# Attention of a language-model tower: the row minimum replaced by a bound, scores and projections in 64-column halves

## The chip, the core and the metric

The kernel runs on one core of a Trainium2 chip. The metric is the device time of one execution in microseconds (us). Before the change it is 3953.49 us, the median of 3 runs (3953.35 to 3955.45).

## The reference, cut to what matters

The kernel computes a two-layer tower: embedding, a recurrent (RWKV) block, a small integer pipeline, then an attention block and a mixture of experts. The change touches only attention. There the input has 8 batches of 1024 tokens with 128 channels, and 8 heads of 16 channels. It is recursive:

```python
def _attn_level(x, w_qkv, b_qkv):
    qkv = (x @ w_qkv + b_qkv).reshape(B, T, 3, H, hd)        # 8, 1024, 3, 8, 16
    q, k, v = ...
    scores = jnp.einsum('bhtd,bhsd->bhts', q, k) * D ** (-0.5)
    attn = jax.nn.softmax(scores, axis=-1)
    entropy = jnp.mean(-jnp.sum(attn * jnp.log(attn), axis=-1) / max_ent)
    out = jnp.einsum('bhts,bhsd->bhtd', attn, v)
    return (out, entropy)

def _fractal(x, w_qkv, b_qkv, depth):
    out, entropy = _attn_level(x, w_qkv, b_qkv)
    if depth < MAX_DEPTH:
        gate = (entropy < ENTROPY_THRESHOLD).astype(x.dtype)
        deeper = _fractal(out, w_qkv, b_qkv, depth + 1)
        return out + gate * deeper
    return out
```

If one attention weight is so small that it becomes 0, its logarithm makes the entropy NaN, the comparison is false and the gate is 0. So besides the softmax the kernel must know whether any weight of a level underflows. For a level that feeds a gate of 0 nothing deeper is computed. With the given inputs two levels run.

## The kernel before, in words

All line numbers are those of the profile. The kernel is hand-scheduled: each engine has its own program, and semaphores order them. `stage_attention` is one of six stages. Its loop over levels (`each_level`) runs a body when the flag `active` is set.

**Slots.** A level is 32 slots: 8 batches times 4 pairs of heads (`PAIRS`). Each slot has 16 steps: 2 halves of 512 queries times 8 tiles of 128 keys. TensorE (`slot` under `block.tensor`) does in step i, in this order:
- `scores_T` (L1125): transposed scores of step i+1, two matmuls (one for each head of the pair), 99 rows by 128 keys, 512 queries, bf16, into `scoreT`. Three of the 99 rows add the negated row maximum.
- `unit` (L1111): one tile of 128 queries times 1024 keys of untransposed scores for the pair two slots ahead, two matmuls of 512 columns, into one of two buffers of `score`. It waits until VectorE has freed the unit two before.
- `products` (L1131): fp32 products of exponentiated scores with `v_aug` (64 columns: values, ones, keys), head 0 onto output partitions 0 to 63 and head 1 onto 64 to 127, into `psV`. Each fp32 matmul leaves two records.
- the uses of the one spare PSUM bank `misc`, in the order that `uses_at` writes out: transposes of the output (p1 at step 0, o0 at step 10), query and key projections of one pair three slots ahead (qa, qb; L1102, 64 output partitions), the transposed maxima (m, step 7, L1118), and in slot 1 of each batch the transposes of the next batch's input (x0, x1) and eight projections by token (t0 to t7, L1098).

**ScalarE** exponentiates scoreT into `pt` (L1049, two in a step), copies psV out (`copy_out`, L1039), and copies projections and their first bf16 part (L1030, L1035). The exp of a slot's step 0 waits for all products of the slot before.

**VectorE** (`steps`) reduces each unit of scores over its 1024 keys (`reduce_unit`): the row maximum `mx` (L861), and, as long as no underflow has been found, the row minimum `mn` (L860). `look_for_zero` compares them for the first partition and writes `seek`, on which each slot branches between a program with and one without the minimum. In step 0 come `half_done` (division by the row sums, entropy terms) and `split_max` (the maximum in three bf16 parts). At a level's end (L992 to L1010) it sums entropy and underflows and sets `active`.

**GpSimd** (POOL) splits the fp32 projections of each pair into three bf16 parts (`split`, L780 to L783), copies values, and adds outputs. **SyncE** (SP) writes these parts to DRAM (L732) and reads them back in twelve transfers for each pair, replicated (L739, L740); it also sends the maxima (L746). A pair's units can't start before its twelve transfers have landed.

```python
def reduce_unit(r, i, count, with_min):
    dve.wait_ge(score_full, count)
    if with_min:
        dve.tensor_reduce(mn[:, r, i:i + 1], score[:, i % 2, :, :], AX.XY, ALU.min)
    dve.tensor_reduce(mx[:, r, i:i + 1], score[:, i % 2, :, :], AX.XY, ALU.max).then_inc(score_free, 1)
```

Of the kernel before, what the change touches and what calls it, by code (L numbers as in the profile page):

```python
# [13 lines left out]
P = 128  # L14
# [537 lines left out]
LN_LEAST = -87.33654475055310  # L552
# [8 lines left out]
V_AT, ONE_AT, K_AT = 0, HD, 2 * HD  # L561

LN_ZERO = LN_LEAST - 1.0
BEGIN = 1

FIRST_USES = ["x0", "x1", "q0a", "q0b", "t0", "t1", "t2", "t3", "q1a", "q1b", "t4", "t5", "t6", "t7", "q2a", "q2b", "m0"]


FIRST_AT = {0: "t4", 1: "t5", 2: "t6", 3: "t7", 8: "q2a", 10: "q2b"}


def uses_at(s, i):
# [9 lines left out]
    if s < SLOTS - PAIRS + 1 and i in q_at:  # L584
        uses += [("qa", "qb")[q_at.index(i)]]
    if s < SLOTS - 1 and i == 7:
        uses += ["m"]
    if p == 1 and not last and i >= STEPS - TPB:
        uses += [f"t{i - (STEPS - TPB)}"]
# [11 lines left out]
def stage_attention(nc, io, X_tok, ACC, ident, ident_bf, parts_dram):  # L601
    with ExitStack() as ctx:
# [7 lines left out]
        b_qk = sb("b_qk", [4 * HD, PAIRS])  # L610
# [6 lines left out]
        qk32 = sb("qk32", [4 * HD, SEQ])  # L617
        rest = sb("rest", [4 * HD, SEQ])
        parts = sb("parts", [4 * HD, SPLITS, SEQ], BF16)
# [5 lines left out]
        oT = sb("oT", [P, 2, HALF])  # L625
        mx = sb("mx", [P, PAIRS, 2 * TPB])
        mn = sb("mn", [P, PAIRS, 2 * TPB])
# [7 lines left out]
        all_max = sb("all_max", [P, SLOTS, 2 * TPB])  # L635
        all_min = sb("all_min", [P, SLOTS, 2 * TPB])
        all_z = sb("all_z", [P, SLOTS, 2 * TPB])
        all_dot = sb("all_dot", [P, SLOTS, 2 * TPB])
        span = sb("span", [1, 2 * TPB])
# [32 lines left out]
        sums_ready = sem("sums_ready")  # L672

        N_QK = 2 * len(PRODUCTS)
        N_M = SPLITS

# [27 lines left out]
        def with_proj(s):  # L704
            return s + 3 < SLOTS
# [7 lines left out]
        with nc.Block() as block:  # L713
            @block.sync
            def _(sp):
# [8 lines left out]
                def send_parts(r, count, before=None):  # L724


                    count, out_count = sp.to_reg(count), sp.to_reg(count * 16)
                    if before is not None:
                        for h in range(2):
                            wait_apart(sp, qk_in[(r - 1) % PAIRS][h], before, consts_in)  # L730
                    sp.wait_ge(parts_ready, count)
                    sp.dma_start(parts_dram, parts[:, :, :]).then_inc(parts_out, 16)  # L732
                    sp.wait_ge(parts_out, out_count)
                    of = parts_dram.rearrange("(a c) s n -> a s c n", c=HD)
# [14 lines left out]
                def slot(s, level):  # L749
                    g = level * SLOTS + s  # L750
                    if with_max(s):
                        send_max((s + 1) % PAIRS, use(level, s, "m") + 1)
                    if with_proj(s):

                        wait_apart(sp, pv_done, g * STEPS + BEGIN, consts_in)
                        send_parts((s + 3) % PAIRS, g + 4, fill(level, s + 2) * (16 * N_QK))

                def body(level):
                    for r in range(3):
                        if r == 0:  # L760
                            sp.wait_ge(pv_done, level * (SLOTS * STEPS) + BEGIN)
                        send_parts(r, level * SLOTS + r + 1, None if r == 0 else (level * BATCH + 1) * (16 * N_QK))
# [6 lines left out]
            def _(pool):  # L769
# [7 lines left out]
                def split(count):  # L777
# [3 lines left out]
                    pool.tensor_tensor(rest[:, :], qk32[:, :], parts[:, 0, :], ALU.subtract)  # L781
                    pool.drain()
                    pool.tensor_tensor(parts[:, 2, :], rest[:, :], parts[:, 1, :], ALU.subtract).then_inc(parts_ready, 1)  # L783
# [17 lines left out]

                def slot(s, level):
                    b, p = divmod(s, PAIRS)
                    last = b == BATCH - 1
                    if p == 0:

                        wait_apart(pool, misc_free, use(level, s, "qa") + BEGIN, preset)
# [9 lines left out]
                    if with_proj(s):  # L817
                        split(level * SLOTS + s + 4)
# [6 lines left out]
                def body(level):  # L825
                    stage(level, 0)
                    for r in range(3):
                        if r == 2:
                            wait_apart(pool, misc_free, first_use(level, "t7") + 1 + BEGIN, preset)
                            values(0)  # L830
                            values(1)
                        split(level * SLOTS + r + 1)
                    each_slot(level, slot)
# [4 lines left out]
            def _(dve):  # L838
                dve.memset(active[:, :], 1).then_inc(active_set, 1)
                dve.memset(mn[:, :, :], 0.0).then_inc(misc_free, BEGIN)  # L840
# [5 lines left out]
                for r in range(PAIRS):  # L846
                    last = dve.memset(v_aug[r][:, :, :, ONE_AT:ONE_AT + 1], 1.0)
# [15 lines left out]
                def look_for_zero(r):  # L863


                    dve.tensor_tensor(span[0:1, :], mn[0:1, r, :], mx[0:1, r, :], ALU.subtract)
                    dve.drain()
                    dve.tensor_scalar(span[0:1, :], span[0:1, :], SCALE, LN_ZERO, ALU.mult, ALU.is_ge)
                    dve.drain()
                    dve.tensor_reduce(seek[:, :], span[0:1, :], AX.X, ALU.min)  # L870
# [993 lines left out]
```

## Time and profile before

| | |
|---|---|
| median of 3 runs | 3953.49 us |
| profiled execution, its own time | 3950.96 us |
| its span, first to last instruction | 3949.2 us |
| mean granted TensorE clock | 0.871 |
| level 1, first product matmul to the end | 757.8 to 2108.4 us |
| level 2, the same | 2214.8 to 3387.3 us |
| DMA over the span | 35 GB/s |

An instruction row has its engine (PE is TensorE, PEld its weight loads, DVE VectorE, ACT ScalarE, SPq the transfers that SyncE issues), its line, the tile written and those read, and the shapes. Matmuls are pipelined and their ends are modelled, so distances between starts tell more of TensorE than durations do.

### The profile page before, as it was taken

What the parts mean: (1) busy time and instruction counts of PE and PEld (TensorE: products, weight loads), DVE (VectorE), ACT (ScalarE), POOL (GpSimd) and SP (SyncE); (2) the same over time, 40 slices, a digit from 0 to 9 for tenths busy, and PEclk for the clock granted to TensorE, in tenths of its full rate; (3) what the DMA queues carried; (4) which work ended last, traced back from release to release, by engine and by line L of the source; (5) the groups of instructions that cost most, each with busy time, mean ns of one, the idle gap of its engine ahead of it and who ended that gap; (6) DMA issues with size and microseconds to landing.
All of it is one profiled execution on the core that took longest, in us unless ns stands there. A gap on an engine that the chain in (4) does not pass through costs nothing. (4 is left out here: it accounts for less than half of the span.)

```text
span 3949.2 us, 43947 instructions
## 1 busy us (share of the span) xinstructions
PE 2973.8 (75%) x11349; PEld 980.5 (25%) x11349; DVE 2949.1 (75%) x5125; ACT 1634.1 (41%) x2787; POOL 1056.9 (27%) x932
## 2 busy tenths in 40 slices
PE   2544534688888888898886899999999999555352
PEld 1222221122222222222221222222222222233131
DVE  6888984999999999999983766666666665388324
ACT  1422321244444454444453355555555555433110
POOL 4434322111211121122111122122122121055563
PEclk7766766699999999999997799999999999777576
DMA  1400000010010011001100011110110110000235
GB/s 40 161 5 11 5 0 22 27 30 25 25 35 27 25 29 31 27 25 31 32 13 24 26 37 29 33 37 26 37 35 27 37 32 19 5 23 9 63 99 156
DMA packets 138464, 136.71 MB, mean 35 GB/s; under 512 B 40059, under 2 KB 104601, under 8 KB 138176
## 3 DMA queue, kind: packets, MB, share of 16 engines
q1 hardware_dynamic: 127936, 122.28, 11.1%
q0 software_dynamic: 10240, 11.25, 1.0%
q8 instruction: 100, 1.64, 0.2%
q14 instruction: 188, 1.54, 0.1%
HBM read 79.44 MB, written 63.05 MB: 36 GB/s over the span
## 5 line engine op out<-in xcount | busy, mean ns | idle before, releaser
L1049 ACT ACTIVATE s_pt<-s_scoreT 128x512 f32<-128x512 f32 x2048 | 1107.7, 593 | 961.7 <-PE s_scoreT L1125 776.1
L861 DVE TENSOR_REDUCE s_mx<-s_score 128x1 f32<-128x1024 f32 x1024 | 1242.8, 1218 | 317.8 <-PE s_score L1111 313.6
L1131 PE MATMUL s_psV<-s_pt,s_v_aug 128*64 128x512 f32 x4096 | 1119.8, 625 | 0.5
L1111 PE MATMUL s_score<-s_ka,s_qa 96*128 96x512 bf16 x2048 | 642.0, 396 | 156.2 <-DVE s_mx L861 135.6
L1125 PE MATMUL s_scoreT<-s_qa,s_ka 99*128 99x512 bf16 x2048 | 623.8, 386 | 68.3 <-ACT s_pt L1049 68.3
L860 DVE TENSOR_REDUCE s_mn<-s_score 128x1 f32<-128x1024 f32 x528 | 641.0, 1214 | 42.2 <-PE s_score L1111 36.8
L780 POOL TENSOR_TENSOR s_parts<-s_qk,s_parts 64x1024 bf16<-64x1024 f32 x64 | 135.8, 2121 | 1312.0 <-ACT s_parts L1035 1312.0
L1125 PEld LDWEIGHTS s_scoreT<-s_qa,s_ka 99*128 99x128 bf16 x2048 | 137.1, 98 | 731.5 <-ACT s_pt L1049 549.6
L1131 PEld LDWEIGHTS s_psV<-s_pt,s_v_aug 128*64 128x64 f32 x4096 | 203.9, 135 | 439.7 <-issue 412.7
L1111 PEld LDWEIGHTS s_score<-s_ka,s_qa 96*128 96x128 bf16 x2048 | 183.6, 99 | 487.4 <-DVE s_mx L861 282.7
L1030 ACT ACTIVATE s_qk<-s_misc,s_b_qk 64x512 f32<-64x512 f32 x128 | 87.3, 682 | 338.4 <-PE s_misc L1102 338.4
L798 POOL COPY s_v_aug<-s_qkv 128x256 f32<-128x256 f32 x64 | 25.4, 397 | 647.8 <-DVE X_tok L908 614.3
L1102 PE MATMUL s_misc<-s_xT,s_w_qk 128*64 128x512 f32 x256 | 153.8, 687 | 7.2 <-ACT s_qk L1030 3.1
L1374 POOL DMA_INDIRECT slot_x<-s_rows,s_slot_b x128 | 128.0, 1000 | 114.8 <-DVE s_slot_b L1492 75.5
L1687 POOL DMA_INDIRECT pair_y<-s_ye,s_xe x128 | 125.1, 977 | 73.7 <-issue 38.5
L433 ACT ACTIVATE s_hB<-s_psB,s_vecs 128x1024 f32<-128x1024 f32 x8 | 9.6, 1206 | 314.7 <-PE s_psB L472 314.7
L783 POOL TENSOR_TENSOR s_parts<-s_rest,s_parts 64x1024 bf16<-64x1024 f32 x64 | 135.8, 2122 | 9.7 <-issue 1.0
L1098 PE MATMUL s_misc<-s_w_tm,s_xT 128*128 128x384 f32 x256 | 130.2, 594 | 10.1 <-DVE s_qkv L894 6.8
L781 POOL TENSOR_TENSOR s_rest<-s_qk,s_parts 64x1024 f32<-64x1024 f32 x64 | 135.7, 2120 | 0.0
L1742 DVE TENSOR_TENSOR s_gT<-s_sg,s_psH 128x256 f32<-128x256 f32 x32 | 13.5, 421 | 157.2 <-ACT s_sg L1732 157.2
L894 DVE TENSOR_TENSOR s_qkv<-s_misc,s_b_tm 128x384 f32<-128x384 f32 x128 | 70.5, 550 | 73.6 <-PE s_misc L1098 73.6
L472 PE MATMUL s_psB<-ident,s_fk 128*128 128x128 f32 x64 | 15.8, 428 | 142.0 <-DVE s_fk L279 142.0
(240 smaller groups left out, 3105.0 us busy)
## 6 DMA issues: line engine op xcount, KB each, us to landing
parts_dram<-s_parts SPq DMA_DIRECT2D x64, 384.0 KB, 3.5
s_ka<-parts_dram SPq DMA_DIRECT2D x128, 96.0 KB
s_qa<-parts_dram SPq DMA_DIRECT2D x128, 96.0 KB
slot_x<-s_empty SPq DMA_DIRECT2D x16, 516.0 KB, 7.0
s_xe<-slot_x SPq DMA_DIRECT2D x32, 258.0 KB, 2.8
pair_y<-s_empty SPq DMA_DIRECT2D x16, 512.0 KB, 6.9
s_ka<-parts_dram SPq DMA_DIRECT2D x128, 64.0 KB
s_qa<-parts_dram SPq DMA_DIRECT2D x128, 64.0 KB
```

What stands on the lines that cost most here:

```text
L780: pool.tensor_tensor(parts[:, 1, :], qk32[:, :], parts[:, 0, :], ALU.subtract)
L781: pool.tensor_tensor(rest[:, :], qk32[:, :], parts[:, 0, :], ALU.subtract)
L783: pool.tensor_tensor(parts[:, 2, :], rest[:, :], parts[:, 1, :], ALU.subtract).then_inc(parts_ready, 1)
L860: dve.tensor_reduce(mn[:, r, i:i + 1], score[:, i % 2, :, :], AX.XY, ALU.min)
L861: dve.tensor_reduce(mx[:, r, i:i + 1], score[:, i % 2, :, :], AX.XY, ALU.max).then_inc(score_free, 1)
L1049: act.activation(pt[:, h, i % 2, :], scoreT[:, h, :], ACT.Exp, scale=SCALE).then_inc(exp_done, 1)
L1098: pe.matmul(misc[:, 0:3 * D], xT[:, bass.ts(j, P)], w_tm[:, :], start=True, stop=True).then_inc(misc_full, 1)
L1102: pe.matmul(misc[0:4 * HD, :], w_qk[:, p, :], xT[:, bass.ts(half, HALF)], start=True, stop=True).then_inc(misc_full, 1)
L1111: last = pe.matmul(score[:, i % 2, half, :], qa[r][0:KROWS, h, bass.ts(t, P)], ka[r][0:KROWS, h, bass.ts(half, HALF)], start=True, stop=True)
L1125: pe.matmul(scoreT[:, h, :], ka[p][:, h, bass.ts(t, P)], qa[p][:, h, bass.ts(th, HALF)], start=True, stop=True).then_inc(scoreT_full, 1)
L1131: last = pe.matmul(psV[h * VW:(h + 1) * VW, :], v_aug[p][:, t, h, :], pt[:, h, i % 2, :], start=(t == 0), stop=(t == TPB - 1))
L1374: pool.indirect_dma_start(out=slot_x, out_offset=bass.IndirectOffsetOnAxis(ap=slot_b[:, k, j:j + 1], axis=0), in_=rows[k][:, j, :], in_off ...
```

## The change

- The minimum pass, `mn`, `look_for_zero`, `all_min` and `all_max` go. The maximum is reduced in 32 groups of 32 keys (`mg`), then over the groups (`join_groups`), and ScalarE exponentiates the gaps of the groups to the row's maximum (`raise_gaps`, step 2).
- A certificate takes their place: `bound_lows` (step 5) works out for each row a bound on how low a score may lie before its weight underflows, and compares it with the norm of the query times the largest norm of a key. POOL supplies the squares. Four one-column transposes (`turn_cert`, use c, step 9) bring the result onto one partition, and `judge_lows` sets `fail`. Only where the certificate fails and no zero was found yet, the slot runs `lowest` on the exponentiated tiles and `find_zeros` twice.
- The slot's branch now comes two steps before the slot (`LEAD`).
- `unit`, `scores_T`, `project_tm` and `project_qk` issue each product as two matmuls of 64 stationary columns, onto output partitions 0 to 63 and 64 to 127.
- `project_qk` projects two pairs at once, in slots 1 and 2 of a batch only (`projected_at`); split, store and ScalarE's copies work on 128 partitions. SyncE stores once for two pairs; in slot 1 it sends the maxima and stores before it loads, in the others it loads first.
- `scores_T` waits for the two exps of a step one by one.
- At a level's end five operations on 512 elements go, and a small copy comes.

```diff
-                def reduce_unit(r, i, count, with_min):
+                def reduce_unit(r, i, count):
                     dve.wait_ge(score_full, count)
-                    if with_min:
-                        dve.tensor_reduce(mn[:, r, i:i + 1], score[:, i % 2, :, :], AX.XY, ALU.min)
-                    dve.tensor_reduce(mx[:, r, i:i + 1], score[:, i % 2, :, :], AX.XY, ALU.max).then_inc(score_free, 1)
...
+                    dve.tensor_reduce(mg[:, i, :], score[:, i % 2, :, :].rearrange("p b n -> p (b n)").rearrange("p (g n) -> p g n", g=GROUPS),
+                                      AX.X, ALU.max).then_inc(score_free, 1)
+
+                def join_groups(r):
+                    dve.drain()
+                    dve.tensor_reduce(mx[:, r, :], mg[:, :, :], AX.X, ALU.max)
+                    dve.drain()
+                    dve.tensor_tensor(gap[:, :, :], mg[:, :, :],
+                                      mx[:, r, :].rearrange("p (n o) -> p n o", o=1).broadcast_to([P, 2 * TPB, GROUPS]),
+                                      ALU.subtract).then_inc(gap_ready, 1)
+                    dve.drain()
+
+                def bound_lows(r, number):
+                    dve.wait_ge(sq_ready, number + 1)
+                    dve.tensor_reduce(norms[:, :, :, :], sq[:, :, :, :, :], AX.X, ALU.add).then_inc(sq_free, 1)
+                    dve.wait_ge(gap_done, number + 1)
+                    dve.tensor_reduce(zb[:, :], gap[:, :, :], AX.X, ALU.add)
+                    dve.tensor_scalar(room[:, :, :].rearrange("p h t -> p (h t)"), mx[:, r, :], -SCALE, LN_ROOM, ALU.mult, ALU.add)
+                    dve.drain()
+                    dve.tensor_scalar(zn[:, :], zb[:, :], 1.0 / NEAR, -NEAR_LESS, ALU.mult, ALU.add)
+                    dve.drain()
+                    dve.scalar_tensor_tensor(out=zb[:, :], in0=zb[:, :], scalar=1.0 / FAR, in1=zn[:, :], op0=ALU.mult, op1=ALU.min)
+                    dve.drain()
...
+                    dve.reciprocal(rq[:, :, :], rq[:, :, :])
+                    dve.scalar_tensor_tensor(out=room[:, :, :], in0=room[:, :, :], scalar=0.0, in1=room[:, :, :],
+                                             op0=ALU.max, op1=ALU.mult)
+                    dve.drain()
+                    dve.tensor_tensor(room[:, :, :], room[:, :, :], rq[:, :, :], ALU.mult)
+                    dve.drain()
+                    dve.tensor_reduce(cert[:, 2:4], room[:, :, :], AX.X, ALU.min, negate=True).then_inc(cert_ready, 1)
+
+                def judge_lows(count):
+                    dve.wait_ge(misc_full, count)
+                    dve.tensor_reduce(worst[:, :], misc[0:1, :].rearrange("p (k n) -> p k n", k=4), AX.X, ALU.max).then_inc(misc_free, 1)
+                    dve.drain()
...
+                    dve.tensor_scalar(fail[:, :], fail[:, :], 0.0, None, ALU.is_gt)
+                    dve.drain()
...
+                def lowest(i, count):
+                    dve.wait_ge(exp_done, count * 2 + BEGIN)
+                    tile = pt[:, :, i % 2, :]
+                    if i % TPB == 0:
+                        dve.tensor_copy(low[:, :, :], tile).then_inc(pt_read, 1)
+                    elif i % TPB < TPB - 1:
+                        dve.tensor_tensor(low[:, :, :], low[:, :, :], tile, ALU.min).then_inc(pt_read, 1)
...
-                def project_qk(p, half, count):
+                def project_qk(n, half, count):
                     pe.wait_ge(misc_free, count + BEGIN)
-                    pe.matmul(misc[0:4 * HD, :], w_qk[:, p, :], xT[:, bass.ts(half, HALF)], start=True,
-                              stop=True).then_inc(misc_full, 1)
+                    u = n % 2
+                    for c in range(2):
+                        last = pe.matmul(misc[c * TILE:(c + 1) * TILE, :], w_qk[:, 2 * u + c, :], xT[:, bass.ts(half, HALF)],
+                                         start=True, stop=True)
+                    last.then_inc(misc_full, 1)
...
                     for half in range(2):
-                        last = pe.matmul(score[:, i % 2, half, :], qa[r][0:KROWS, h, bass.ts(t, P)],
-                                         ka[r][0:KROWS, h, bass.ts(half, HALF)], start=True, stop=True)
+                        for c in range(2):
+                            last = pe.matmul(score[c * TILE:(c + 1) * TILE, i % 2, half, :], qa[r][0:KROWS, h, bass.ts(2 * t + c, TILE)],
+                                             ka[r][0:KROWS, h, bass.ts(half, HALF)], start=True, stop=True)
                     last.then_inc(score_full, 1)
...
-                def scores_T(p, i):
+                def scores_T(p, i, done=None):
                     th, t = i // TPB, i % TPB
                     for h in range(2):
-                        pe.matmul(scoreT[:, h, :], ka[p][:, h, bass.ts(t, P)], qa[p][:, h, bass.ts(th, HALF)],
-                                  start=True, stop=True).then_inc(scoreT_full, 1)
+                        if done is not None:
+                            pe.wait_ge(exp_done, done * 2 + h + 1 + BEGIN)
+                        for c in range(2):
+                            last = pe.matmul(scoreT[c * TILE:(c + 1) * TILE, h, :], ka[p][:, h, bass.ts(2 * t + c, TILE)],
+                                             qa[p][:, h, bass.ts(th, HALF)], start=True, stop=True)
+                        last.then_inc(scoreT_full, 1)
```

## Rows read from the trace of the kernel before

**Rows 1.** The page: busy time, share of the span and instructions of each engine.

```profile
PE 2973.8 (75%) x11349; PEld 980.5 (25%) x11349; DVE 2949.1 (75%) x5125; ACT 1634.1 (41%) x2787; POOL 1056.9 (27%) x932
```

**Rows 2.** Windows: levels 1, 2, two slots. Columns: us, busy (count) PE, PEld, DVE, ACT, POOL, clock.

```profile
757.80:2108.40 1350.60, 1197.43 (x4593) 317.59 (x4593) 1248.48 (x1763) 657.13 (x1213) 242.07 (x208) 0.97 0.10 27
2214.80:3387.30 1172.50, 1133.39 (x4592) 328.61 (x4593) 729.81 (x1193) 656.83 (x1213) 241.95 (x208) 1.00 0.11 31
...
2664.99:2700.73 35.74, 34.47 (x142) 9.72 (x141) 23.26 (x37) 20.61 (x40) 10.22 (x11) 1.00 0.12 35
2700.73:2743.44 42.71, 41.63 (x167) 13.53 (x166) 27.34 (x45) 21.60 (x42) 7.06 (x4) 1.00 0.11 29
```

**Rows 3.** The page: costliest groups. Columns: count | busy us, mean ns | idle before, releaser.

```profile
L1049 ACT ACTIVATE s_pt<-s_scoreT 128x512 f32<-128x512 f32 x2048 | 1107.7, 593 | 961.7 <-PE s_scoreT L1125 776.1
L861 DVE TENSOR_REDUCE s_mx<-s_score 128x1 f32<-128x1024 f32 x1024 | 1242.8, 1218 | 317.8 <-PE s_score L1111 313.6
...
L860 DVE TENSOR_REDUCE s_mn<-s_score 128x1 f32<-128x1024 f32 x528 | 641.0, 1214 | 42.2 <-PE s_score L1111 36.8
...
L1131 PEld LDWEIGHTS s_psV<-s_pt,s_v_aug 128*64 128x64 f32 x4096 | 203.9, 135 | 439.7 <-issue 412.7
```

**Rows 4.** Timeline, TensorE in level 2. Columns: start us, us from first start to end.

```profile
2600.79 1.08 PE L1131 MATMUL s_psV<-s_pt,s_v_aug 128*64 128x512 f32 x4
2601.70 1.02 PE L1102 MATMUL s_misc<-s_xT,s_w_qk 128*64 128x512 f32 x2
...
2606.61 0.60 PE L1125 MATMUL s_scoreT<-s_qa,s_ka 99*128 99x512 bf16 x2
2607.05 0.60 PE L1111 MATMUL s_score<-s_ka,s_qa 96*128 96x512 bf16 x2
2607.58 1.08 PE L1131 MATMUL s_psV<-s_pt,s_v_aug 128*64 128x512 f32 x4
2608.59 0.61 PE L1125 MATMUL s_scoreT<-s_qa,s_ka 99*128 99x512 bf16 x2
```

**Rows 5.** Timeline of the experts' stage, and the window of 16 of its matmuls.

```profile
3718.81 1.49 PEld L1707 LDWEIGHTS s_psH<-s_xeT,s_w 128*64 128x64 f32 x16 [0.49 <-ACT s_xeT L1729]
3718.81 1.95 PE L1707 MATMUL s_psH<-s_xeT,s_w 128*64 128x256 f32 x16 [0.25 <-ACT s_xeT L1729]
...
3719.00:3720.30 1.30, 1.30 (x14) 0.87 (x13) 1.00 0.13 50
```

**Rows 6.** Timeline, TensorE over a slot's end in level 2.

```profile
2590.19 1.08 PE L1131 MATMUL s_psV<-s_pt,s_v_aug 128*64 128x512 f32 x4
...
2592.54 0.61 PE L1125 MATMUL s_scoreT<-s_qa,s_ka 99*128 99x512 bf16 x2 [0.43 <-ACT s_pt L1049]
...
2593.51 1.08 PE L1131 MATMUL s_psV<-s_pt,s_v_aug 128*64 128x512 f32 x4
2594.52 0.66 PE L1139 MATMUL s_misc<-ident,s_oT 128*128 128x128 f32 x4
2595.01 0.60 PE L1125 MATMUL s_scoreT<-s_qa,s_ka 99*128 99x512 bf16 x2
```

**Rows 7.** Timeline, VectorE after the same slot's end: half_done, split_max, three reductions.

```profile
2595.21 0.21 DVE L902 RECIPROCAL s_rz<-s_misc 128x8 f32<-128x8 f32 x1 [0.37 <-PE s_misc L1139]
...
2597.12 0.17 DVE L876 TENSOR_SCALAR s_mparts<-s_mx 128x16 bf16<-128x16 f32 x1
2597.37 0.25 DVE L878 SCALAR_TENSOR_TENSOR s_mrest<-s_mx,s_mparts 128x16 f32<-128x16 f32 x1
...
2598.62 3.50 DVE L861 TENSOR_REDUCE s_mx<-s_score 128x1 f32<-128x1024 f32 x3 [0.15 <-issue]
```

**Rows 8.** Timeline, VectorE at the end of level 1: one of five removed.

```profile
2117.18 0.69 DVE L1003 TENSOR_REDUCE s_sums<-s_all_min 128x1 f32<-128x512 f32 x1
```

**Rows 9.** Timeline, SyncE: the last of slot 1's twelve loads.

```profile
2584.65 0.41 SPq L740 DMA_DIRECT2D s_qa<-parts_dram  x1
```

**Rows 10.** Timeline, VectorE: the first reduction ahead of level 2.

```profile
2152.65 1.23 DVE L860 TENSOR_REDUCE s_mn<-s_score 128x1 f32<-128x1024 f32 x1 [11.07 <-PE s_score L1111]
```

More of the change, by code:

```diff
@@ L1 @@
+import math
 from contextlib import ExitStack
@@ L625, in stage_attention @@
         oT = sb("oT", [P, 2, HALF])
+        mg = sb("mg", [P, 2 * TPB, GROUPS])
+        gap = sb("gap", [P, 2 * TPB, GROUPS])
+        zb = sb("zb", [P, 2 * TPB])
+        zn = sb("zn", [P, 2 * TPB])
         mx = sb("mx", [P, PAIRS, 2 * TPB])
-        mn = sb("mn", [P, PAIRS, 2 * TPB])
+        sq = sb("sq", [P, 2, TPB, 2, HD])
+        norms = sb("norms", [P, 2, TPB, 2])
+        room = sb("room", [P, 2, TPB])
+        rq = sb("rq", [P, 2, TPB])
+        cert = sb("cert", [P, 4])
+        worst = sb("worst", [1, 4])
+        fails = sb("fails", [1, 2])
+        fail = sb("fail", [1, 1])
+        found = sb("found", [1, 1])
+        seen = sb("seen", [P, 1])
+        seen_now = sb("seen_now", [P, 2])
+        low = sb("low", [P, 2, HALF])
+        tick = sb("tick", [1, 1])
         mrest = sb("mrest", [P, 2 * TPB])
@@ L816, in slot @@
                         values(1)
-                    if with_proj(s):
-                        split(level * SLOTS + s + 4)
+                    start = projected_at(s)
+                    if start is not None:
+                        split(level * PROJECTIONS + (start // 2 + 1))
                     if s > 0:
@@ L826, in body @@
                     stage(level, 0)
[L827 to L832, printed above, removed]
+                    for n in range(2):
+                        split(level * PROJECTIONS + (n + 1))
+                    wait_apart(pool, misc_free, first_use(level, "t7") + 1 + BEGIN, preset)
+                    for v in range(2):
+                        values(v)
+                    squares(0, level * SLOTS)
                     each_slot(level, slot)
@@ new lines, in step, with share @@
+                    if i == 0 and with_max(s):
+                        split_max((p + 1) % PAIRS, s + 1)
+                    if i == 5 and with_max(s):
+                        bound_lows((p + 1) % PAIRS, g + 1)
+                def share(s, level, with_min):
+                    g = level * SLOTS + s
+                    if not with_min:
+                        dve.memset(tick[:, :], 0.0).then_inc(pt_read, STEPS)
+                    if s > 0:
+                        for i in range(STEPS - LEAD, STEPS):
+                            step(s - 1, i, level)
+                    for i in range(STEPS):
+                        if with_min:
+                            lowest(i, g * STEPS + i + 1)
+                        if i < STEPS - LEAD or s == SLOTS - 1:
+                            step(s, i, level)
@@ L967, in body @@
+                    with dve.Else():
+                        share(s, level, False)
                 def body(level):
```

296 lines of the change are left out of this document (191 added, 105 removed).

## The prediction, made before the changed kernel was run

> **What bounds the kernel now.** I began with the page's busy shares [rows 1]: TensorE and VectorE are both at 75%, which names no limit. So I cut the span at the first product matmul of each level [rows 2]. Two levels of attention run: 1350.6 us and 1172.5 us, 64% of the span. In the first VectorE is busy for 1248 of 1351 us (92%), in the second TensorE for 1133 of 1173 (97%). The groups by line [rows 3] say why: the min pass runs 528 times, that is all 512 units of level 1 and the 16 units of level 2's first pair; the max pass runs 1024 times. In level 2 the kernel has found a zero and skips the min. So level 1 is bound by two reductions a unit, level 2 by TensorE, at 35.74 us for three slots and 42.71 for the fourth of a batch [rows 2], 149.93 together.
>
> **TensorE's step.** In level 2 [rows 4] an undisturbed step goes 2606.61, 2607.05, 2607.58, 2608.59: scoreT pair 0.44, score pair 0.53, four product records 1.01, sum 1.98. A 512-column bf16 matmul streams 0.216 (0.44 for two), so two score matmuls that cost 0.53 hold 0.09 of change from full width to 64 columns. Four product records that are followed by another 64-column matmul take 0.91 (2600.79 to 2601.70); followed by a full-width one 1.01: 0.10 for changing back. 0.91 is 0.48 + 0.43, so another 0.05 goes into the first records after the change. With every matmul in 64-column halves, and the two halves side by side, a step is 4 x 0.216 + 2 x 0.427 = 1.72 us: **0.26 saved**.
>
> Are halves free? The nearest row is the experts' [rows 5]: 16 records of 256 fp32 columns onto 64 output partitions, each with its own 64-column load, in 1.95 us. They start in pairs; 1.95 less the last record's 0.41 is 1.54 over 7 pairs, 0.22 a pair, which is 256 fp32 columns at 2 cycles, 2.4 GHz (granted clock 1.00 there). That is the cadence wanted, with all loads hidden. It isn't bf16; that doubt stands below.
>
> **Sum per slot**, from the 35.74 us of an ordinary slot of level 2 and the 42.71 of the one that stages the next batch [rows 2]:
> - Fifteen steps x 0.26 = 3.9. Step 15 (2590.19 to 2593.51, 3.32) waits for ScalarE, 0.43 idle [rows 6]; there 0.05 + 0.09 of changes go and the first scoreT no longer waits for the second exp (0.22): 0.36. Together -4.26.
> - Query/key projection: a half is two records 0.43 apart (1.02 less the last one's 0.59 [rows 4]), 0.85. Now two pairs go at once, in slots 1 and 2 of four only: slots 0 and 3 lose 2 x 0.85 = 1.70, slots 1 and 2 nothing.
> - Transposes stay full width, 0.49 for four [rows 6], and need both changes for themselves: +0.19 each, two a slot, four in slot 1. Eight token projections in slot 1 become halves: -0.10 each.
> - The certificate's four one-column transposes: at least 4 x 0.053 of streaming (0.2), at most twice the 0.49 of the output transposes; I take 0.5, as they too change width.
> - VectorE. Of the chunks that come between two reductions only what exceeds its slack stops TensorE. A reduction can start 0.64 after its unit's first matmul and takes 1.22, and a unit waits for the one two before: slack 2 x 1.72 - 0.64 - 1.22 - 0.12 = 1.46 us. Back-to-back reductions come every 1.14 (3.50 for three [rows 7]), so each later step gives back 0.58. A 512-element operation is 0.69 [rows 8], about 0.61 in a row of them; a small dependent one 0.25 (2597.12 to 2597.37 [rows 7]). **bound_lows** (step 5) is two of the first, nine dependent small ones: 3.4 us. It makes reduction 6 late by 3.4 - 0.5 = 2.9, TensorE by 2.9 - 1.46 = **1.45**. **judge_lows** with the choice is 0.6 + 4 x 0.25 = 1.6 at step 9, when all but about nothing of the lateness is gone: 1.1 late, hidden. **join_groups** (1.4, after step 15) lies in the gap of step 15, but what follows, half_done and split_max (2595.21 to 2598.62, 3.41, less 0.3 for the copies removed), then reaches over the slack by 0.25; in slot 2 the projection takes that up, in slot 1 the longer steps take up some 0.6 of the 1.45.
> - ScalarE: 2 x 0.593 a step [rows 3] against 1.72; its extra exp (0.6) at step 2 is hidden. POOL: a split of 6.5 us for two pairs instead of one, and the squares, hidden. SyncE: the store is twice as large, in every other slot. Now the last load of slot 1 is issued at 2584.65, 8.9 us before the slot ends at 2593.51 [rows 9]; a slot some 3 us shorter and a store of perhaps 2 us more leave about 4. If that cover went, each microsecond would cost 14 in all.
>
> Slots 0 and 3: 35.74 - 4.26 - 1.70 + 0.38 + 0.5 + 1.7 = 32.4. Slot 2: 35.74 - 4.26 + 0.38 + 0.5 + 1.45 = 33.8. Slot 1: 42.71 - 4.26 + 0.76 - 0.8 + 0.5 + 0.8 = 39.7. **Batch 138.2**, 11.7 less; seven of them, and some 12 for the last one, which stages nothing, -94: level 2 takes 1078.
>
> Level 1 becomes the same if the certificate holds in it: 1350.6 - 1078 = **-272**. This depends on data: I put the reference's own queries and keys of its first level through the formula of the change (room/|q| against the largest |k|, both with the scale). It passes in all 32 slots; the tightest has 2.19 against 2.17. In level 2 it fails in all (5.4 against 0), so its first slot runs the new search: 16 more passes over 128x1024 (1.14 + a drain, 20 us) and twice find_zeros, twelve 512-element operations and small ones (10 us each), on top of 29.1 us of VectorE's own: 69 instead of 32.4, **+36**; there a zero is found and the rest is as summed.
>
> Around: ahead of level 2 the units of two pairs run from the first reduction at 2152.65 to 2214.80 [rows 10, 2], VectorE-bound. 16 min passes go (-18), join, bound_lows, judge (7 to 8, their waits included) and a slower first store (1) come: -9. Ahead of level 1, 32 min passes go: -27. At each level's end five 512-element operations go and one small copy comes [rows 8]: -3 each, -6.
>
> Total -94 - 272 + 36 - 9 - 27 - 6 = -372. The profiled execution took 3950.96 (its span 3949.2): 3579. The median of the runs is 2.5 above it: about **3581 us**, forecast 3580.
>
> **Rivals.**
> 1. *The halves expose their weight loads.* A 64-column load is 135 ns [rows 3]. If each of the four pairs of a step waited for it, x = 0.135 costs 3968 pairs x 0.135 = 536, less some 100 of VectorE stalls that a longer step takes in: **4016, slower**. It decides from x = 0.12 on. Rows 5 speak against it, and so do the loads of the products; for it, that none of them is bf16. With about a third of it exposed, 0.05: 3580 + 200 - 65 = 3715. The Trainium skill bears on this: TensorEngine Tiling (Restrictions) says that column tiling disables fast weight load, and TensorE: Matmul & The Clock Gate (LDWEIGHTS) prices a load at columns / 1.2 GHz, and lets it overlap a running matmul only in another row group. By that a step would be at least 1.72 + 4 x 0.053 = 1.93 (an estimate from that page). Rows 5 don't agree: there 16 loads begin together with the matmuls of the same rows of the array and end before them, and the cadence is that of streaming alone. So 1.72 stays. Chance of 0.05 or so 0.13, of the slower case 0.05.
> 2. *VectorE becomes the bound.* Its sum in an ordinary slot is 16 x 1.14 + 10.9 = 29.1 of 32.4 us (join 1.4, half_done and split_max 3.1, bound_lows 3.4, judge 1.6, mT 0.2, the other half_done 1.2). If the max with 32 results is slower than with one, or the small operations take 0.33 as some do, a batch is 142 to 143: **3650**. For it: the chain of small operations is uncosted by any one row. Chance 0.18.
> 3. *VectorE's additions hide.* Then no stall, 4.6 us a batch less: **3505**. The ends of bound_lows on which nothing waits would have to be shorter than I have them. Chance 0.12.
> 4. *The change doesn't do what it says:* the certificate fails in level 1, by rounding at 2.17 against 2.19 and onwards; VectorE's slot would be 69 us in level 1, 32 x 36 more: 4730, slower. One slot alone would be +36. Chance 0.02.
>
> **How the numbers follow.** Forecast 0.50, the others 0.13, 0.05, 0.18, 0.12, 0.02. From 3495 (stalls gone, a little more) to 3700 (VectorE bound, or a third of the 0.05-case) lie 0.8. A measurement can tell about 0.2%, 8 us. All faster cases are far beyond it: faster 0.92, within 0.2% 0.01, slower 0.07.
>
> **What would show it.** No L860; the max reduction on 32 groups near 1.22 us; steps of 1.72 at rest in both levels, at a granted clock of 1.00; batches of about 138 us in both; step 6 or 7 of a slot at about 3.2, behind bound_lows; the search in one slot only, level 2's first. Wrong if undisturbed steps are 1.9 or more (rival 1), if VectorE is over 92% busy in both levels (2), if the search runs in level 1 (4).

## The result and the profile after

The changed kernel takes **3782.8 us** (median of 4 runs, 3779.02 to 3785.49) against 3953.42 beside it: ratio 0.9567, 95% interval 0.9551 to 0.9584. It is 171 us faster, where 373 were forecast (3953 to 3580); 3783 lies 83 us above the range and 203 above the forecast. First the page: busy time by engine, the groups (count | busy us, mean ns | idle before, releaser) and the two queues that load instructions.

```profile
PE 2742.7 (72%) x15957; PEld 1175.5 (31%) x15957; DVE 2789.1 (74%) x5701; ACT 1586.7 (42%) x2723; POOL 941.3 (25%) x964
...
q8 instruction: 140, 2.29, 0.3%
q14 instruction: 282, 2.31, 0.2%
...
L920 DVE TENSOR_REDUCE s_mg<-s_score 128x32 f32<-128x1024 f32 x1024 | 1225.5, 1220 | 199.3 <-PE s_score L1291 166.7
L1323 PE MATMUL s_psV<-s_pt,s_v_aug 128*64 128x512 f32 x4096 | 1075.9, 605 | 11.9 <-ACT s_oT L1202 11.5
L1291 PE MATMUL s_score<-s_ka,s_qa 96*64 96x512 bf16 x4096 | 654.6, 401 | 194.3 <-DVE s_mg L920 180.8
...
L1316 PEld LDWEIGHTS s_scoreT<-s_qa,s_ka 99*64 99x64 bf16 x4096 | 219.7, 110 | 631.8 <-ACT s_pt L1218 455.9
...
L1114 DVE MEMSET s_tick<- 1x1 f32 x63 | 3.7, 59 | 136.5 <-issue 136.5
```

The min pass is gone (no L860, [rows 3]), the max with 32 group results costs 1220 ns where it cost 1218. Two rows are new as limits: TensorE waits 180.8 us for VectorE (`s_mg`, L920), and VectorE stands idle for 136.5 us ahead of L1114, the first instruction of a slot's program. The windows of both levels, of slots 2 and 3 of one batch, and of level 2's first slot, with the columns of [rows 2]:

```profile
732.40:1910.40 1178.00, 1049.68 (x6805) 418.83 (x6801) 913.23 (x1750) 635.17 (x1185) 183.54 (x223) 0.98 0.09 30
2002.50:3224.50 1222.00, 1061.52 (x6805) 421.26 (x6801) 947.81 (x1804) 635.26 (x1185) 183.48 (x223) 0.96 0.08 29
2578.01:2618.72 40.71, 33.86 (x215) 13.29 (x213) 32.23 (x57) 20.84 (x40) 10.45 (x12) 0.96 0.11 39
2618.72:2653.20 34.48, 30.74 (x199) 12.27 (x195) 26.52 (x54) 16.95 (x32) 1.91 (x3) 0.95 0.07 24
2002.50:2075.78 73.28, 38.75 (x203) 13.40 (x201) 59.37 (x100) 18.77 (x36) 1.19 (x2) 0.76 0.00 1
```

Neither engine is at its limit in a level: TensorE is busy for 1049.68 of 1178.00 us (89%), VectorE for 913.23 (78%). Level 1 lost 173 us instead of 272, level 2 became 49.5 us longer instead of 58 shorter (-94 + 36). Most slots of a kind lie within 1.2 us of each other. Slot 2 is the odd kind: 40.65 to 42.12 in all 14 batches that stage another, where 33.8 was forecast.

**The step itself came out as worked out.** TensorE's timeline:

```profile
2644.75 0.62 PE L1316 MATMUL s_scoreT<-s_qa,s_ka 99*64 99x512 bf16 x4
2645.20 0.60 PE L1291 MATMUL s_score<-s_ka,s_qa 96*64 96x512 bf16 x4
2645.64 1.02 PE L1323 MATMUL s_psV<-s_pt,s_v_aug 128*64 128x512 f32 x4
2646.50 0.60 PE L1316 MATMUL s_scoreT<-s_qa,s_ka 99*64 99x512 bf16 x4
2646.93 0.60 PE L1291 MATMUL s_score<-s_ka,s_qa 96*64 96x512 bf16 x4
2647.36 1.02 PE L1323 MATMUL s_psV<-s_pt,s_v_aug 128*64 128x512 f32 x4
```

From product to product 2645.64 to 2647.36 is 1.72; four halves take 0.43 to 0.45, as two full matmuls did [rows 4], the four product records 0.86 instead of 1.01. The 64-column bf16 loads (110 ns each on the page) are hidden.

**Slot 2: VectorE beside POOL.** First VectorE, then POOL, in the same microseconds; below them TensorE, and the window in which it comes back.

```profile
2591.51 0.68 DVE L937 TENSOR_REDUCE s_norms<-s_sq 128x32 f32<-128x512 f32 x1
2592.10 0.68 DVE L939 TENSOR_REDUCE s_zb<-s_gap 128x16 f32<-128x512 f32 x1
2592.70 2.02 DVE L940 TENSOR_SCALAR s_room<-s_mx 128x16 f32<-128x16 f32 x1
2594.80 0.18 DVE L942 TENSOR_SCALAR s_zn<-s_zb 128x16 f32<-128x16 f32 x1
2595.05 1.94 DVE L944 SCALAR_TENSOR_TENSOR s_zb<-s_zb,s_zn 128x16 f32<-128x16 f32 x1
2597.06 0.18 DVE L946 TENSOR_TENSOR s_room<-s_room,s_zb 128x16 f32<-128x16 f32 x1
2597.31 0.61 DVE L949 TENSOR_SCALAR s_rq<-s_norms 128x16 f32<-128x16 f32 x1
...
2599.02 2.36 DVE L920 TENSOR_REDUCE s_mg<-s_score 128x32 f32<-128x1024 f32 x2
```

```profile
2590.29 2.13 POOL L827 TENSOR_TENSOR s_parts<-s_qk,s_parts 128x1024 bf16<-128x1024 f32 x1 [6.38 <-ACT s_parts L1197]
2592.56 2.13 POOL L829 TENSOR_TENSOR s_qk<-s_qk,s_parts 128x1024 f32<-128x1024 f32 x1
2594.83 2.12 POOL L831 TENSOR_TENSOR s_parts<-s_qk,s_parts 128x1024 bf16<-128x1024 f32 x1
2597.17 0.72 POOL L838 TENSOR_TENSOR ACC<-ACC,X_tok 128x256 f32<-128x256 f32 x1 [0.22 <-issue]
```

```profile
2600.30 1.06 PE L1291 MATMUL s_score<-s_ka,s_qa 96*64 96x512 bf16 x4 [5.17 <-DVE s_mg L920]
2601.15 1.91 PE L1323 MATMUL s_psV<-s_pt,s_v_aug 128*64 128x512 f32 x4
2602.86 0.91 PE L1316 MATMUL s_scoreT<-s_qa,s_ka 99*64 99x512 bf16 x4
```

```profile
2600.30:2603.00 2.70, 2.70 (x10) 0.95 (x12) 2.33 (x3) 0.00 (x0) 0.00 (x0) 0.50 0.01 2
```

Lay the first two side by side. L940 works on 16 columns and has a median of 276 ns over the run; here it takes 2.02 us and ends at 2594.72, just after POOL's L829 (2594.69). L944 (median 176 ns) takes 1.94 and ends at 2596.99, behind L831 at 2596.95; L949 ends at 2597.92, behind L838 at 2597.89. L942 and L946, which begin while POOL is between two operations, take 0.18. The two reductions lie beside POOL's L827 and aren't stretched. bound_lows takes 7.57 us here, from its first operation to its last (median of slots 2), where it takes 3.71 in slot 0 and 3.28 in slot 1. TensorE then waits 5.17 us, and comes back at the lower clock: the last line has a granted clock of 0.50 (1.2 GHz), and the four product records take 1.71 (2601.15 to 2602.86) instead of 0.86. By medians step 7 of slot 2 takes 7.54 us and step 8 takes 3.20, against 1.73 and 1.78 where nothing is stretched (experiment 3). The same happened to two slots 1 that were late: their L956 took 2.03 us and ended with POOL's L827, and they are 45.4 and 45.5 us long where most slots 1 take 41.5.

**The branch.** VectorE where one slot's program ends and the next one's begins; the first line is the branch on its sequencer, with its start rounded to 0.1 us:

```profile
L1130 DVEq COMPARE_BRANCH  x1: 63/63/63, 2649.9 to 2649.9; - x1
2649.30 1.22 DVE L920 TENSOR_REDUCE s_mg<-s_score 128x32 f32<-128x1024 f32 x1 [0.48 <-PE s_score L1291]
2652.73 0.06 DVE L1114 MEMSET s_tick<- 1x1 f32 x1 [2.21 <-issue]
2652.83 2.35 DVE L920 TENSOR_REDUCE s_mg<-s_score 128x32 f32<-128x1024 f32 x2
```

The branch (L1130) stands at 2649.94, the first instruction behind it at 2652.72: 2.8 us, and 2.8 to 3.1 in most other slots. The trace of the transfers says what it waits for. Of the 65 branches of this line 53 take 2.2 to 3.1 us, and each of these has a packet of the instruction queue q14 inside it (here at 2650.93, 0.49 us long). The other 12 take 0.08 to 0.56 us and have none. In level 2 of the kernel before the same branch took 0.2 to 0.5 us, under a reduction, and had no packet either. The new program with the search is longer, so the branch over it jumps further. That the length decides whether code has to be loaded is likely, but no run varies it alone.

### The profile page after: what moved, and what is told of

Same layout as the page of the kernel before. It is cut to its first block and busy times, and to the rows that moved or that the text cites. A ratio compares the mean times of both kernels' runs of the same rounds, so it can differ in the third digit from the quotient of the medians.

```text
span 3783.7 us, 56690 instructions
## 1 busy us (share of the span) xinstructions
PE 2742.7 (72%) x15957; PEld 1175.5 (31%) x15957; DVE 2789.1 (74%) x5701; ACT 1586.7 (42%) x2723; POOL 941.3 (25%) x964
## 5 line engine op out<-in xcount | busy, mean ns | idle before, releaser
L920 DVE TENSOR_REDUCE s_mg<-s_score 128x32 f32<-128x1024 f32 x1024 | 1225.5, 1220 | 199.3 <-PE s_score L1291 166.7
L1291 PE MATMUL s_score<-s_ka,s_qa 96*64 96x512 bf16 x4096 | 654.6, 401 | 194.3 <-DVE s_mg L920 180.8
L1316 PE MATMUL s_scoreT<-s_qa,s_ka 99*64 99x512 bf16 x4096 | 648.6, 389 | 61.4 <-ACT s_pt L1218 56.4
L1316 PEld LDWEIGHTS s_scoreT<-s_qa,s_ka 99*64 99x64 bf16 x4096 | 219.7, 110 | 631.8 <-ACT s_pt L1218 455.9
L1291 PEld LDWEIGHTS s_score<-s_ka,s_qa 96*64 96x64 bf16 x4096 | 224.2, 113 | 455.0 <-DVE s_mg L920 269.6
L1323 PEld LDWEIGHTS s_psV<-s_pt,s_v_aug 128*64 128x64 f32 x4096 | 290.2, 139 | 204.7 <-ACT s_oT L1202 14.8
L827 POOL TENSOR_TENSOR s_parts<-s_qk,s_parts 128x1024 bf16<-128x1024 f32 x32 | 68.2, 2131 | 675.2 <-ACT s_parts L1197 675.2
L838 POOL TENSOR_TENSOR ACC<-ACC,X_tok 128x256 f32<-128x256 f32 x64 | 46.3, 723 | 519.7 <-DVE X_tok L1056 512.6
L1272 PE MATMUL s_misc<-s_w_tm,s_xT 128*64 128x384 f32 x512 | 115.0, 531 | 32.7 <-DVE s_qkv L1042 20.3
L854 POOL TENSOR_TENSOR s_sq<-s_q_tm 128x256 f32<-128x256 f32 x64 | 39.6, 619 | 343.5 <-DVE s_norms L937 335.5
L1042 DVE TENSOR_TENSOR s_qkv<-s_misc,s_b_tm 128x384 f32<-128x384 f32 x128 | 71.0, 554 | 57.8 <-PE s_misc L1272 52.0
L1114 DVE MEMSET s_tick<- 1x1 f32 x63 | 3.7, 59 | 136.5 <-issue 136.5
L478 PE MATMUL s_psB<-s_fk,s_w_fk 128*128 128x512 f32 x128 | 72.2, 705 | 41.2 <-DVE s_fk L288 40.6
```

Source lines behind the costliest of these rows:

```text
L478: last = pe.matmul(dst[:, bass.ts(h, HALF)], w, src[:, bass.ts(h, HALF)], start=start, stop=stop)
L827: pool.tensor_tensor(parts[:, 1, :], qk32[:, :], parts[:, 0, :], ALU.subtract)
L838: pool.tensor_tensor(ACC[:, tiles, cols], ACC[:, tiles, cols], X_tok[:, tiles, cols], ALU.add)
L920: dve.tensor_reduce(mg[:, i, :], score[:, i % 2, :, :].rearrange("p b n -> p (b n)").rearrange("p (g n) -> p g n", g=GROUPS), AX.X, ALU.ma ...
L1042: dve.tensor_tensor(qkv[:, j, :], misc[:, 0:3 * D], b_tm[:, :], ALU.add).then_inc(misc_free, 1)
L1272: last = pe.matmul(misc[c * TILE:(c + 1) * TILE, 0:3 * D], xT[:, bass.ts(2 * j + c, TILE)], w_tm[:, :], start=True, stop=True)
```

## The experiments

Medians and ratios are against the kernel before, run beside them. Slot lengths are medians, read from the first product matmul of each slot to that of the next; a level's first slot and its last batch, which stages nothing, are left out.

**1 to 3. The two causes, singly and together.** Theory P: the stretched operations in slot 2. Theory B: the long branch.

```diff
-                    if i == 5 and with_max(s):
+                    if i == (2 if p == 2 else 5) and with_max(s):
```

> Theory P (a shared way into SBUF): in slot 2 of a batch, small VectorE operations of bound_lows that run during POOL's split stretch from 0.2-0.3 us to 2.0 us each, 3.9 us a slot, and TensorE stops 5.8 us and then runs at the lower clock for some steps. With bound_lows at step 2 of slot 2, ahead of POOL's split, the stretched ones go and slot 2 falls from 40.7 us to 34 to 36: 15 slots x 5 to 6.5 us, so 3690 to 3710 us in all. Rival S (SyncE and its transfers are late in slot 2, the wait at step 8 is for them): nothing changes, 3770 to 3790. Rival: bound_lows at step 2 follows half_done and split_max so closely that its whole 3.4 us stop TensorE there: 3730 to 3760.

Measured: **3694.9** (0.9352, 0.9336 to 0.9367); slot 2 is 34.95 instead of 40.7. P gave 88 us.

```diff
                 def slot(s, level):
+                    if s > 0:
+                        share(s, level, False)
+                        return
```

> Only slot 0 of a level still chooses between the two programs of VectorE; slots 1 to 31 always take the one without search (for these inputs the same work as before). Theory B (the taken branch over the longer program costs VectorE 2.8 us, and its sequencer can't run ahead): the 2.2 us pause before the tick memset goes; slots 0 and 3 fall from 34.4 to 32.7 us, slots 1 and 2 by some 0.9 each: 5.2 us a batch, 78 us in all, so about 3705 us. Rival: the pause is absorbed, because half_done waits for TensorE's transposes anyway: less than 20 us, 3765 or more.

Measured: **3721.6** (0.9419, 0.9403 to 0.9434), 61 us where 78 were expected; slots 0 and 3 33.25 (expected 32.7), slot 1 40.47. The code is no longer loaded at a branch; the page of this run has

```profile
q14 instruction: 168, 1.38, 0.1%
```

against 282 packets in the changed kernel: 114 fewer for 62 slots that no longer branch. VectorE's idle time ahead of L1114 falls from 136.5 to 4.3 us; 61 of these 132 us came off the whole. That the rest was hidden by TensorE's slack is argued, not traced.

> Both edits. If the port and the branch are what the prediction lacked, a batch is 138 to 141 us instead of 151 and the whole 3590 to 3640 us. If either saves only time that the other gives back, it is no better than the better of the two alone (about 3700).

Measured: **3631.4** (0.9192, 0.9176 to 0.9207), 151 us less, the sum of the two (149). The levels take 1103.1 us (granted clock 1.00) and 1139.2 (0.98). A batch is 33.24 + 40.47 + 33.89 + 33.24 = 140.8. Of the first level's excess over the forecast (1178.0 against 1078) 75 us are gone and 25 are left.

**4. The halves.** Scores as full-width matmuls again, in both places:

```diff
-                        for c in range(2):
-                            last = pe.matmul(score[c * TILE:(c + 1) * TILE, i % 2, half, :], qa[r][0:KROWS, h, bass.ts(2 * t + c, TILE)],
+                        last = pe.matmul(score[:, i % 2, half, :], qa[r][0:KROWS, h, bass.ts(t, P)],
```

> Scores and transposed scores as one full-width matmul each again, all else as changed (projections stay in halves). Theory: an undisturbed step is 1.98 us again instead of 1.73; of the 0.26 x 992 = 258 us VectorE's stops take in a part, since a longer step gives it more slack (1.96 us instead of 1.46, and 0.84 back a step instead of 0.58): 13 us of stops a batch shrink to about 5. So +80 to +160 us, 3865 to 3945. Rival: the halves are worth their whole 258 us, 4040; or nothing, because VectorE sets the pace anyway: 3785.

Measured: **3883.6** (0.9831, 0.9815 to 0.9847). The undisturbed step is 1.98 again, so a step's 0.26 is shown. But by the step count 0.26 x 992 (62 slots of 16 steps in which both kinds of scores run) is 258 us, and the halves are worth 101 in this kernel: slots grow by 1.0 to 2.4, not by 4. In slot 0, which grows by 1.2, the steps show where the rest stays. Steps 2 and 7, which VectorE holds up, get shorter (3.42 to 2.43 and 3.28 to 2.76), as a longer TensorE step gives VectorE's chains slack. That is 2.0 us, and a part of it was the branch's stop. Steps 0, 9, 10 and 15, with full-width transposes or the slot's end, grow by only 0.03 to 0.13: another 0.8.

**5. The kernel before without its min pass**: its slots run the program without the minimum in level 1 too, so the zero isn't searched there (the branch on `seek` replaced by `steps(s, level, False)`).

> The kernel before, without the min pass (and without the branch) in its slots; only the units ahead of a level still take minima, so the underflow count rests on those. Full-width scores, one pair projected a slot. Theory: level 1 falls from 1350.6 us to level 2's 1172 to 1176, nothing else moves: 3770 to 3780 us. If so the whole rest of the change (halves, paired projections, certificate, search, longer program) nets to nothing in the changed kernel's 3783. Rival: without the min pass something else holds level 1 (POOL, the transfers): 3850 or more.

Measured: **3774.0** (0.9544, 0.9528 to 0.956), with level 1 as long as level 2:

```profile
757.43:1931.00 1173.57, 1135.02 (x4594) 329.02 (x4593) 728.51 (x1194) 656.86 (x1213) 241.97 (x208) 1.00 0.11 30
```

Leaving out the minimum gains 180 us by itself, the whole change 171. As it stands, everything else in the change nets to nothing: halves and projections only pay back what the certificate, the stretch and the branch cost.

**6. A complete version.** One program a slot, its search behind a small condition in each step, and bound_lows at step 2 of slot 2:

```diff
+                    searching = dve.value_load(seek[0:1, 0:1], min_val=0, max_val=1)
...
                     for i in range(STEPS):
-                        if with_min:
+                        with dve.If(searching > 0):
```

> A whole kernel: bound_lows at step 2 of slot 2, and one program for a slot in which each step of the search stands behind a small branch of its own (17 a slot, and one at the start), so that every slot can still search. Theory B says that a branch over a short stretch costs the sequencer 0.1 to 0.5 us and hides behind reductions of 1.2 us, so this comes to within 25 us of the kernel with one branch: 3630 to 3655. Rival: the small branches add up on the sequencer (17 x 0.5 us = 8.5 a slot) and hold VectorE: 3750 or more.

Measured: **3669.1** (0.9277, 0.9261 to 0.9292), 14 us above the expected range. The read of `seek` at the slot's start is still there, and its branch, now over a single instruction, takes 0.22 us, so it isn't the read that cost 2.8. Small conditions aren't free: steps 2 and 7 take 2.96 to 3.05 and 3.47 against 2.48 and 3.28 in experiment 3, 0.76 us for all of slots 0 and 3 (34.0 against 33.24).

**7. The stretch, brought about** in slot 1: `i == (2 if p == 2 else 7 if p == 1 else 5)` on experiment 3.

> Both edits as in e3_both, but in slot 1 bound_lows runs at step 7 instead of 5, beside POOL's split. Theory P: its small operations stretch to the ends of POOL's 2.1 us operations, some 4 us a slot, and slot 1 grows from 40.5 to 43.5 to 46: 3675 to 3715 us. Rival (slot 2 was slow because of its place in the slot, not because of POOL): slot 1 moves by less than 1 us, 3615 to 3645.

Measured: **3747.0** (0.9476, 0.946 to 0.9492): slot 1 goes from 40.5 to between 47.8 and 50.8, and L940 and L944 are stretched there, beside POOL's L829 and L831. The direction was right and the expected size (3675 to 3715) too small. TensorE shows why:

```profile
2533.86 1.01 PE L1308 MATMUL s_misc<-ident,s_cert 128*1 128x128 f32 x4 [5.48 <-DVE s_qkv L1042]
```

In slot 1 TensorE needs the one `misc` bank in each step, and the instruction that frees it (L1042) is queued behind bound_lows on VectorE.

**8. The certificate's price.** On experiment 3, its VectorE work is left out (the expectation says which).

> As e3_both, with the certificate's VectorE work left out (the gaps, all of bound_lows and judge_lows but their semaphores); the four transposes, the squares and the exp of the gaps stay. Level 2's first slot searches as before. It measures what the certificate costs VectorE where nothing disturbs it. By the prediction's slack sum: 1.5 at step 7 and 0.75 at step 2 of slots 0 and 3, 1.2 in slot 2 and 1.5 to 2.5 in slot 1: 7 to 8 us a batch, 105 to 120 us in all and some 8 ahead of the levels: 3500 to 3530. Rival: TensorE's steps hide it already, above 3600.

Measured: **3540.5** (0.8954, 0.8939 to 0.8969), 10 us above the expected range: slots 0 and 3 31.75, slot 1 39.67, slot 2 32.72. The certificate on VectorE costs 91 us even with no stretch, less than the 105 to 120 expected. Step 7 falls from 3.28 to 1.73; step 2 stays at 2.49, so that one is half_done's and split_max's.

**9 and 10. bound_lows in two parts**, so that no chain exceeds TensorE's slack: steps 4 and 6, in slot 2 steps 2 and 3; on the kernels of experiments 6 and 3.

> A whole kernel, as e6_inline, with bound_lows cut in two parts of some 1.8 us: steps 4 and 6 (in slot 2 steps 2 and 3, both ahead of POOL's split). Slack theory: what lies between two reductions stops TensorE only by what exceeds 1.46 us of slack, so two parts of 1.8 with a reduction's 0.58 gained back between them stop it by nearly nothing: step 7 falls from 3.47 to about 1.8 in slots 0 and 3, in slot 2 step 4 falls by 0.3 to 1.3. Some 4 us a batch, 60 us in all: 3595 to 3630. Rival (VectorE is short of time in sum, not only in bursts; the work is the same): 3655 to 3670.

> The same cut of bound_lows on the kernel of e3_both (one branch in a level, 3631 us). Slack theory: 3560 to 3595. Rival (sum, not bursts): 3620 to 3635.

Measured: **3696.6** (0.9357, 0.9341 to 0.9373) and **3656.4** (0.9255, 0.9239 to 0.927), 27 and 25 us slower than without it; both expectations missed. Slots 0 and 3 did what was expected (33.24 to 32.12), but slot 1 grew to 41.82 and slot 2 to 36.89. Two moments of experiment 10, VectorE in slots 1 and 2:

```profile
2456.89 1.71 DVE L955 SCALAR_TENSOR_TENSOR s_room<-s_room 128x16 f32<-128x16 f32 x1
...
2493.34 0.11 DVE L955 SCALAR_TENSOR_TENSOR s_room<-s_room 128x16 f32<-128x16 f32 x1
2493.52 2.02 DVE L958 TENSOR_TENSOR s_room<-s_room,s_rq 128x16 f32<-128x16 f32 x1
```

and POOL at the same times:

```profile
2456.42 2.15 POOL L827 TENSOR_TENSOR s_parts<-s_qk,s_parts 128x1024 bf16<-128x1024 f32 x1 [36.48 <-ACT s_parts L1205]
...
2493.38 2.13 POOL L827 TENSOR_TENSOR s_parts<-s_qk,s_parts 128x1024 bf16<-128x1024 f32 x1 [6.38 <-ACT s_parts L1205]
```

Both second parts had drifted into POOL's split. In slot 1 an operation of 0.11 us begins 0.5 us behind POOL's and takes 1.71, and the slot is 1.35 us longer.

**11 and 12. Two parts in slots 0 and 3 only**, where POOL doesn't split; again on the kernels of experiments 3 and 6.

```diff
-                    if i == (2 if p == 2 else 4) and with_max(s):
+                    if i == (5, 2, 4, 4)[(p + 3) % 4] and with_max(s):
                         bound_lows((p + 1) % PAIRS, g + 1)
-                    if i == (3 if p == 2 else 6) and with_max(s):
+                    if i == (5, 2, 6, 6)[(p + 3) % 4] and with_max(s):
                         bound_lows_rest()
```

> The kernel of e3_both (one branch a level, bound_lows at step 2 of slot 2; the search of slots other than a level's first left out, which these data never use) with bound_lows in two parts (steps 4 and 6) in slots 0 and 3 alone; slot 1 keeps it whole at step 5, slot 2 whole at step 2. Theory T (the loss of the two runs before comes only from the second part meeting POOL's split: L955 in slot 1 and L958 in slot 2, each stretched to 1.7 to 2.0 us): slots 0 and 3 stay at 32.1, slot 1 returns to 40.5, slot 2 to 33.9, a batch is 138.6, and 30 slots x 1.12 = 34 us go from 3631: 3590 to 3605. Rival U (two parts lose in themselves, by more short operations and waits between reductions): slots 1 and 2 keep part of their loss: 3631 or more.

> The complete kernel of e6_inline with the same: bound_lows in two parts in slots 0 and 3 alone. In the run with two parts in all slots these slots took 33.0 to 33.1 against 34.0. Theory T: 30 slots x 0.95 = 28 us less than 3669: 3635 to 3650. Rival U: 3669 or more.

Measured: **3597.6** (0.9102, 0.909 to 0.9114) and **3639.6** (0.9212, 0.92 to 0.9225). Both lie in the range of theory T: in the first, slots 0 and 3 take 32.1, and slots 1 and 2 are back at 40.47 and 33.89. So two parts don't lose in themselves, where POOL rests. Slots 1 and 2 are not cut here, so their return doesn't say what their loss was; for POOL as its cause speak the rows of experiment 10. The second is the best complete version, 143 us faster than the change and 313 faster than the kernel before.

## Why the prediction was wrong in size

**Right, and shown.** The step (1.98 to 1.72; experiment 4 undoes it). Rival 1 is refuted: no load is exposed. The slack sum, in the main: with both causes gone, slot 2 is 33.9 (forecast 33.8), slots 0 and 3 33.24 (32.4), slot 1 40.47 (39.7), a batch 140.8 against 138.2. The certificate holds in level 1, and the search runs in one slot; one of its lines runs 12 times in all, which is once through one slot's program:

```profile
L986 DVE TENSOR_TENSOR s_low<-s_low,s_pt 128x1024 f32<-128x1024 f32 x12 | 14.6, 1218 | 0.3 <-issue 0.3
```

Level 2's first slot took 68.4 with one branch (forecast 69), 73.28 as changed. Ahead of level 1 25 us went (forecast 27); the gap between the levels is 92.1 (1910.4 to 2002.5) after 106.4, so 14.3 went for the forecast's 9 and 3 and a little more.

**The step that failed: "POOL: a split of 6.5 us ..., hidden".** It is hidden as work of its own, but it holds back the small VectorE operations that begin beside it. That step costed POOL by its own length and asked who waits for it, not which VectorE operations run beside it. It also left out that TensorE comes back from such a stop at the lower clock. The term is 88 us (experiment 1). The squares, which the same step calls hidden, hold VectorE too: L942 takes 0.49 instead of 0.18 in 34 of 64 cases, and each time ends 0.03 us behind POOL's L855. A warning stood in the trace of before, VectorE and POOL at the end of level 1:

```profile
2111.53 0.62 DVE L915 TENSOR_TENSOR s_dots<-s_dots,s_rz 128x8 f32<-128x8 f32 x1
```

```profile
2111.41 0.72 POOL L790 TENSOR_TENSOR ACC<-ACC,X_tok 128x256 f32<-128x256 f32 x1 [24.19 <-DVE X_tok L908]
```

An 8-column operation takes 0.62 us instead of its median of 0.175 and ends with POOL's, and the prediction counted such lengths as scatter ("0.33 as some do").

**The step that was missing: the branch.** The sum changes what a slot's program holds but never prices the jump between programs, and so costs it at what it was before, nothing. The term is 61 us (experiment 2).

**Terms that were mis-sized.** With these two put right 51 us of the 203 remain (experiment 3). The steps of experiments 3 and 8 settle a part. In slots 0 and 3 step 2 takes 2.48 where the sum had about 1.97 (split_max's "0.25 over the slack"): 0.5 a slot. The certificate's transposes are 0.64 a slot, not 0.5 (the step that holds them takes 2.37, an undisturbed one 1.73). In slot 1, where the `misc` bank carries a projection in every step, they are 0.92 (step 9 takes 3.29 in experiment 8, a step with a token projection alone 2.37). And "judge_lows ... hidden" fails there; TensorE in experiment 11:

```profile
2419.93 0.60 PE L1313 MATMUL s_misc<-ident,s_cert 128*1 128x128 f32 x4
2421.30 0.87 PE L1280 MATMUL s_misc<-s_w_tm,s_xT 128*64 128x384 f32 x4 [0.77 <-DVE s_worst L965]
```

It waits 0.77 us for the first operation of judge_lows; by medians step 9 takes 3.89 with the certificate's VectorE work and 3.29 without it, 0.6. On the other side bound_lows costs less than the sum had: 0.25 instead of 0.8 in slot 1 (step 7, 1.98), and 1.17 instead of 1.45 in slot 2 (step 4, 2.90). By batch that is 2 x (0.5 + 0.14) for slots 0 and 3, 0.42 + 0.6 - 0.55 for slot 1 and 0.14 - 0.28 for slot 2: 1.6 of the 2.6, and for two levels of 7.6 batches some 25 of the 51 us. The other 26 us are not traced to rows.

**Rival 2** gave 3650 for a different reason and isn't what happened: VectorE is 78% busy in both levels, far from the 92% that would have shown it, and the max pass has its forecast length. Its other condition, that the small operations could be dearer, pointed the right way, but by a spread of 0.08 us each and not by a hold of 2. Rival 3 (VectorE's additions hide) is refuted by experiment 8: they cost 91 us.

## What to carry to other kernels

Ahead of adding a chain of small VectorE operations, look at what POOL does in the same microseconds, and put the chain where POOL rests; read the longest duration of each small group, not its mean, for signs of it. A second program for a rare case is not free in the common one: price the jump over it from the trace, and keep slots that cannot need it straight. When a long step of the bounding engine is shortened, its gain is cut by every chain that lived in its slack: by the step count the halves were worth 258 us, and 101 were had.

## What the runs showed of the hardware

**Held to the end, not slowed in proportion.** An elementwise VectorE operation on SBUF that begins while a POOL tensor operation runs mostly ends just behind it, 0.03 to 0.04 us for the long ones, whatever its own size: 1.94 for 0.18 (L944), 2.02 for 0.28 (L940), 0.61 for 0.18 (L949); the same in experiments 7 (14 of each again) and 10. Two lines of the changed kernel are not held: L953 (16 cases of 0.11 us beside POOL's L854 or L847) and L970 (12 cases of 0.14 us on one element, beside L838). Yet the statement of L953 is held by L827 in experiment 10 (its L955, 1.71 and 2.0). Why it is held in one place and not in the other stays open. One-input reductions (L937, L939) beside the same POOL operations keep their 0.68, and so do operations that read PSUM (L1042, 0.56). SBUF — State Buffer, a page of the Trainium skill (section SBUF: two separate sides), says that VectorE and GpSimd share one pair of ports as an exclusive lock, which the one that starts first holds for its whole instruction, against VectorE operations with two SBUF inputs or in a two-port mode. The trace agrees for L944, which has two inputs, and for the reductions, which aren't held; it doesn't for L953, which has two inputs and ran free. L940 and L949 have one input, and no run shows the mode that they run in. By that rule the prediction could have laid slot 2's chain beside the 6.5 us of split and found the hold.

**A jump that loads code.** Branch to next instruction: 2.8 us (2649.94 to 2652.72) over the long program, 0.2 to 0.5 before. Runtime: NRT & Kernel Launch (Instruction fetch mechanics), of the Trainium skill, says that instructions are prefetched in sequence only, and that a taken branch out of what is loaded waits for a transfer of its target. The trace agrees: the 53 long branches have a packet of the instruction queue inside them, and the 12 short ones have none.

**Weight loads.** Four 64-column bf16 matmuls with four loads onto the same rows of the array take 0.43 us, as two 128-column ones do, with the granted clock at 1.00 over the whole of experiment 3's first level.
